# Flamingo block with top-2 experts: the last groups' routing spread over VectorE's gaps, each block's row numbers copied in its own step

**Profile.** One profiled execution on the slowest core, in us unless ns is written; L12 is line 12 of the kernel. 1 busy time (PEld: TensorE's weight loads), 2 busy tenths in 40 slices (PEclk: granted clock), 3 DMA queues, 4 the chain that ended last, 5 costly groups with the idle time before them and its releaser, 6 DMA issues.

```text
span 758.4 us, 23508 instructions
## 1 busy us (share of the span) xinstructions
PE 728.1 (96%) x7980; PEld 605.2 (80%) x7981; DVE 586.2 (77%) x1270; ACT 377.6 (50%) x671; POOL 397.4 (52%) x308
## 2 busy tenths in 40 slices
PE   7999999999999999998899999999999999999994
PEld 6567767767677766776899988999999999999993
DVE  5688879798897989796778778776767677777761
ACT  3686776767677667754344432333333333333331
POOL 5145445767576666674533648444444353444434
PEclk9999999999999999999999999999999999999998
DMA  8552353536282625433888885333333333333322
GB/s 293 161 145 108 140 167 116 180 128 225 77 286 78 231 98 182 153 116 93 254 224 223 228 205 123 53 52 50 49 49 49 50 47 54 49 51 49 51 37 29
DMA packets 93177, 93.88 MB, mean 124 GB/s; under 512 B 59312, under 2 KB 77936, under 8 KB 92720
## 3 DMA queue, kind: packets, MB, share of 16 engines
q1 hardware_dynamic: 31184, 64.97, 25.8%
q0 software_dynamic: 13392, 18.03, 13.7%
q10 hardware_dynamic: 48528, 9.92, 7.6%
HBM read 53.89 MB, written 37.95 MB: 121 GB/s over the span
## 4 chain that ended last, share of the span: by engine, by line
DMA 40%; issue 7%; POOL 3%; PE 1%; ACTq 1%; DVE 1%; ACT 1%; POOLq 0%; DVEq 0%
DMA out<-y,meta 40%; POOL records L1757 2%; POOL out L1751 1%; PE h_ps L1484 0%; ACTq L158 0%; ACT y L1556 0%; ACT hid L1549 0%; PE h_ps L1528 0%; DVE last_stats L1659 0%; DVE ht_l L1629 0%; POOLq L70 0%; ACTq L160 0%; DVE ht_h L1627 0%; ACTq L1535 0%; DVE bx L165 0%
## 5 line engine op out<-in xcount | busy, mean ns | idle before, releaser
L1751 POOL DMA_INDIRECT out<-y,meta x71 | 157.4, 2217 | 198.4 <-DMA out<-y,meta 178.8
L1484 PE MATMUL h_ps<-bx_h,w_now 128*128 128x128 f16 x2272 | 194.7, 219 | 3.0 <-DVE bx_l L1615 1.6
L1497 PE MATMUL pair_ps<-weights,ht_h 128*128 x1136 | 190.7, 273 | 1.9 <-issue 1.3
L1484 PEld LDWEIGHTS h_ps<-bx_h,w_now 128*128 128x128 f16 x2272 | 152.6, 98 | 6.8 <-DVE bx_l L1615 2.6
L1484 PE MATMUL h_ps<-bx_l,w_now 128*128 128x128 f16 x1136 | 156.4, 219 | 0.9 <-issue 0.9
L1497 PE MATMUL pair_ps<-weights,ht_l 128*128 x568 | 154.8, 273 | 0.0
L1497 PEld LDWEIGHTS pair_ps<-weights,ht_h 128*128 128x128 f16 x1136 | 110.2, 97 | 17.9 <-issue 3.4
L1556 ACT ACTIVATE y<-pair_ps,meta 128x256 f32<-128x256 f32 x71 | 33.7, 475 | 172.3 <-DVE meta L1610 114.8
L1306 POOL TENSOR_TENSOR r_l<-r,r_h 128x512 f16<-128x512 f32 x62 | 75.3, 1215 | 73.6 <-ACT r_h L832 71.7
L1627 DVE CAST ht_h<-hid 128x1024 f16<-128x1024 f32 x71 | 50.1, 706 | 81.5 <-ACT hid L1549 76.6
L1549 ACT ACTIVATE hid<-h_ps 128x1024 f32<-128x1024 f32 x71 | 72.7, 1023 | 62.7 <-PE h_ps L1484 59.6
(11 more groups left out here) (250 smaller groups left out, 1235.9 us busy)
## 6 DMA issues: line engine op xcount, KB each, us to landing
stage<-in_w SPq DMA_DIRECT2D x16, 1024.0 KB
w_split<-split SPq DMA_DIRECT2D x14, 1024.0 KB, 6.5
weights<-w_split SPq DMA_DIRECT2D x14, 1024.0 KB
rows<-records ACTq DMA_DIRECT2D x268, 32.0 KB
xin<-in_x SPq DMA_DIRECT2D x7, 512.0 KB, 5.4
x_even<-in_x SPq DMA_DIRECT2D x4, 512.0 KB
x_odd<-in_x SPq DMA_DIRECT2D x4, 512.0 KB
out<-x_even SPq DMA_DIRECT2D x4, 512.0 KB
```

The costliest lines, as they stand in the source:

```text
L1484: last = nc.tensor.matmul(h_ps[r % 2][:, c, :], w1_now[:, r % 2, s, k * F + c * P:k * F + c * P + P], xt[:, r % 2, k, :], start=(j == 0 an ...
L1497: last = nc.tensor.matmul(y_ps[r % 2], ht[:, r % 2, c, :], weights_at(e, s, WN // 2 + c * D, D).rearrange("p o n -> p (o n)"), start=(c == ...
L1751: pool.indirect_dma_start(out, bass.IndirectOffsetOnAxis(meta[:, r, 0:1].bitcast(U32), 0), y[:, r % 2, :], None, compute_op=ALU.add).then_ ...
```

**Timings so far.**

| | before |
|---|---|
| median of 3 runs | 757.85 us (756.53 to 765.16) |
| the profiled execution | 760.15 us, its span 758.4 us |
| granted TensorE clock | 0.995 of full speed |
| TensorE matmuls busy | 728.1 us (96%) |
| VectorE busy | 586.2 us (77%) |
| GpSimd busy | 397.4 us (52%) |
| ScalarE busy | 377.6 us (50%) |

**Computes.**

```python
# x (4, 1024, 256); ctx (4, 64, 256); 16 heads of 64; 8 experts, F = 1024
def xattn(q, k, v, w_qs, w_ks, w_vs, w_proj, b_proj):
    qh = einsum('bld,hdk->hblk', q, w_qs)
    kh = einsum('bld,hdk->hblk', k, w_ks)
    vh = einsum('bld,hdk->hblk', v, w_vs)
    attn = softmax(einsum('hblk,hbmk->hblm', qh, kh), axis=-1)
    out = einsum('hblm,hbmk->hblk', attn, vh) * qh
    out = out.transpose(1, 2, 0, 3).reshape(q.shape[0], q.shape[1], -1)
    return out @ w_proj.T + b_proj

def ffn(x, gate_w, w1, w2):
    xt = x.reshape(-1, D)
    logits = einsum('td,ed->te', xt, gate_w)
    w_topk, sel = top_k(logits, 2)
    w_topk = softmax(w_topk)
    combine = zeros((T, E)).at[arange(T)[:, None], sel].add(w_topk)
    h = silu(einsum('td,edf->tef', xt, w1))
    y = einsum('tef,efd->ted', h, w2)
    return einsum('ted,te->td', y, combine).reshape(x.shape)

x = x + tanh(g_xattn[0]) * xattn(layernorm(x), ctx, ctx, w_qs, w_ks, w_vs, w_proj, b_proj)
x = x + tanh(g_ffn[0]) * ffn(layernorm(x), gate_w, w1, w2)
```

**Change tried.** In attention, `place_rows` moves from the first gap of step 5 to the last gap of step 4. The update of `next_row` (`count_rows`, new) is taken out of `pick_rows` and moves from the third gap of step 5 to the first. After the last group, three parts of the block table move to steps 1, 2 and 3 of the drain, and the turning of the first block's rows stands behind the step's product with q. In the experts, the routing of each of the last two groups, so far done in three bursts between VectorE's steps, is spread over the gaps of steps 6 to 8 (j = 0) and 12 to 14 (j = 1). The row numbers and weights of a block (`copy_meta`) are copied in the block's own step ahead of the split of its hidden values, so far at the end of the step before. 24 blocks in place of 20 are written out ahead of the loop, and one small GpSimd operation (`ln2_rstd_of(1)`) stands a block later.

```diff
-def pick_rows(nc, dve, job_ps, r, s, carry, g):
+def count_rows(nc, dve, job_ps, s, carry, g):
+
     dve.wait_ge(s.route_ops, g * ROUTE + 5)
     nc.vector.tensor_tensor(carry.next_row[:, :], job_ps[:, TG * E:(TG + 1) * E], carry.next_row[:, :], ALU.add).then_inc(s.pos_read, 1)
+
+
+def pick_rows(nc, dve, r, s, g):
+    dve.wait_ge(s.route_ops, g * ROUTE + 5)
     nc.vector.tensor_tensor(r.mask[:, :, :, :], r.pos[:, :, :].unsqueeze(1).broadcast_to([P, 2, TG, E]), r.mask[:, :, :, :],
                             ALU.mult).then_inc(s.route_ops, 1)
...
-            if p == 4 and gap == 1:
-                both_masks(nc, dve, route, routed, g - 2)
+            if p == 4:
+                if gap == 1:
+                    both_masks(nc, dve, route, routed, g - 2)
+                if gap == 4:
+                    place_rows(nc, dve, job_ps, route, routed, carry, g - 2)
             if p == 5:
                 if gap == 1:
-                    place_rows(nc, dve, job_ps, route, routed, carry, g - 2)
+                    count_rows(nc, dve, job_ps, routed, carry, g - 2)
...
                 if gap == 3:
-                    pick_rows(nc, dve, job_ps, route, routed, carry, g - 2)
+                    pick_rows(nc, dve, route, routed, g - 2)
...
+            if p < 5:
+                times_q(n - 5, NP + p - 5)
+            if p in (1, 2, 3):
+                rest_of_table(p + 3)
             if p == 2:
                 dve.wait_ge(carry.rows_in[0], BLOCK_LOADS)
                 turn_rows(nc, carry.xt, carry.rows, 0).then_inc(carry.x_turned, 1)
-            if p < 5:
-                times_q(n - 5, NP + p - 5)
...
-            if p == 3:
-                rest_of_table(4)
...
-                rest_of_table(5)
-        rest_of_table(6)
...
-    HEAD = 5 * RB
+    HEAD = 6 * RB
...
                 x_low(i + 1, (r + 1) % RB)
                 between(i, 2)
+            copy_meta(i, r)
             if isinstance(i, int) and i == 0:
-                copy_meta(0, 0)
...
             split_h(i, r)
             between(i, 3)
-            if there(i + 1):
-                copy_meta(i + 1, (r + 1) % RB)
             between(i, 4)
...
-            if i == 4:
-                turn_logits(nc, dve, job_ps, route, routed, j)
-                best_logits(nc, dve, route, routed, j)
-                best_experts(nc, dve, route, routed, j)
-                choice_masks(nc, dve, route, routed, carry, j)
-            if i == 5:
-                both_masks(nc, dve, route, routed, j)
-            if i == 7:
-                place_rows(nc, dve, job_ps, route, routed, carry, j)
...
-                row_numbers(nc, dve, route, routed, carry, j, slot[j])
...
+            for j in range(2):
+                choose_at = 6 + j * BEHIND
+                if i == choose_at:
+                    if gap == 0:
+                        turn_logits(nc, dve, job_ps, route, routed, j)
+                    if gap == 1:
+                        best_logits(nc, dve, route, routed, j)
+                    if gap == 2:
+                        best_experts(nc, dve, route, routed, j)
+                    if gap == 3:
+                        choice_masks(nc, dve, route, routed, carry, j)
+                if i == choose_at + 1 and gap == 0:
+                    both_masks(nc, dve, route, routed, j)
+                if i == choose_at + 2:
+                    if gap == 0:
+                        place_rows(nc, dve, job_ps, route, routed, carry, j)
+                    if gap == 1:
+                        if j == 1:
+                            dve.wait_ge(carried_in, 16 * LEFT)
+                        record_weights(nc, dve, route, routed, carry, j, rec[j])
+                    if gap == 2:
+                        count_rows(nc, dve, job_ps, routed, carry, j)
+                        pick_rows(nc, dve, route, routed, j)
+                    if gap == 3:
...
+                        row_numbers(nc, dve, route, routed, carry, j, slot[j])
...
-            if j == 0 and i == -1:
-                ln2_rstd_of(0)
-            if j == 1 and i == -2:
-                ln2_rstd_of(1)
+            if i == -1:
+                ln2_rstd_of(j)
```

More of the change, by code:

```diff
@@ L1733, in between @@
         def between(i, gap):
-            if isinstance(i, int) and LATE_AT <= i < LATE_AT + 4:
+            if not isinstance(i, int):
+                return
+            for j in range(2):
[22 more added lines that the diff above has]
+                    if gap == 3:
+                        if j == 1:
+                            dve.wait_ge(routed.pos_read, 2)
+                            nc.vector.tensor_tensor(count1[:, :], carry.next_row[0:1, :], carry.region_start[:, :], ALU.subtract).then_inc(table_ops, 1)
+                            nc.vector.tensor_copy(pad_first[:, :], carry.next_row[0:1, :]).then_inc(pad_slots, 1)
+                        row_numbers(nc, dve, route, routed, carry, j, slot[j])
+            if LATE_AT <= i < LATE_AT + 4:
                 op = 2 + 5 * (i - LATE_AT) + gap
```

**Outcome.** Change in run time: -0.48%.

| | before | after |
|---|---|---|
| median of 21 runs | 760.81 us (755.73 to 765.16) | 756.51 us (754.30 to 760.34) |
| the profiled execution, span | 758.4 us | 756.3 us |
| granted TensorE clock | 0.995 | 0.993 |
| TensorE's first warm-up matmul of the experts | 357.67 us | 353.61 us |
| TensorE's last matmul ends | 748.47 us | 745.72 us |

The ratio of after to before is 0.9952, with a 95% interval of 0.9931 to 0.9973: 3.7 us of 760.8, with an interval of 2.1 to 5.2 us. The median of 757.85 us ahead of the prediction came from three runs; over 21 runs the same kernel lies 3 us higher.

The account below looks back on a forecast made before the run. TensorE was taken to pace attention, and the chain of indirect additions to set the experts' end. Terms of 3.5 + 1.1 + 0.3 = 4.9 us off 757.85 gave about 753.0 us, range 749.5 to 757.0.

Parts of the forecast that it names:

- the start of the sum: Whole kernel: the 757.85 us from which the prediction took its 4.9 us.
- term for the end of attention: End of attention: an earlier block table gives back 0.7 us and perhaps 0.4 us, 1.1 us in the sum.
- five waits of TensorE in attention: Before step 5's input transposes: 4.0 us of waits for VectorE's next_row update, 3 to 4 us expected back, 3.5 counted.
- hardly any other wait: Attention: TensorE has hardly any other wait that could replace those removed, so 3 to 4 us come back.
- a wait of 1.62 us: Experts: TensorE's one wait for VectorE, behind the routing burst; the change should remove it, with 0.3 us counted.
- a chain of indirect additions: Experts: output additions, each started after the previous landed, set the end; the change takes nothing from them.
- a distance of 5.16 us to the next: Late in the experts: additions follow each other at 5.16 us with 4.40 us of landing, close to TensorE's pace.
- Spreading the routing, copy_meta and 24 blocks written out: Experts: spread routing and relaxed copy_meta wait should remove the 1.62 us wait, 0.3 counted; more blocks remove no visible wait.
- The way to a slower kernel: Attention and experts: place_rows waits for position sums, copy_meta delays hidden values; 764 us. Chance of over 1% slower 0.03.

**Why the prediction was right in direction and too large in size.**

- **The steps that failed are the start of the sum and its term for the end of attention.** The prediction took 4.9 us off a start of 757.85 us; over 21 runs that kernel has 760.81 us, so that the measured 756.51 us lie 1.3 us below the start used and 4.3 us below the true one. And of 1.1 us counted for the end of attention, 0.62 us came back.
- **The cause of the gain was named rightly.** The prediction put it at five waits of TensorE in attention, 4.0 us in all, for VectorE's update of `next_row` (the running count of rows per expert), of which 3 to 4 us should come back; 3.5 us went into the sum. With the attention part of the change alone the kernel was 0.57% faster (ratio 0.9943, interval 0.9917 to 0.9969), and with the experts part alone it stayed where it was (0.9998, 0.9981 to 1.0016). A group of attention fell from 41.57 to 40.92 us: 0.65 us of each wait of 0.8 us, 3.25 us in five groups. This is the main cause of the measured 0.48% (ratio 0.9952, interval 0.9931 to 0.9973).
- **The end of attention was mis-sized.** The prediction counted 1.1 us for moving the block table's operations out of the way: 0.7 us for a product with q and 0.4 us for the start of the experts. Both waits did shrink (0.79 us to none, 1.41 to 0.33 us), but 0.62 us came back. In the last group TensorE now waits 0.51 us for the residual of the group before and 0.23 us for GpSimd's low half of the attention result. They follow from a collision: a small operation of the block table on VectorE, so far 0.09 us ahead of a subtraction on GpSimd, now starts 0.01 us after it and ends only when it has ended. It takes 1.22 us in all four traces of kernels with the new attention, and 0.20 or 0.21 us in all seven without. The rest of the difference is not traced. The prediction's sentence that TensorE has hardly any other wait to take the place of those removed was the wrong one here.
- **The experts: the right number, for a reason that stays open.** In the second phase the prediction let 0.3 of a wait of 1.62 us count, because a chain of indirect additions, each behind the one before, would set the end and swallow the rest. That the part is worth nothing was measured (0.9998). The reason was not settled. For the chain speaks the trace of the kernel with the experts part alone: TensorE needed 2.5 us less from the warm-up to its last matmul (388.3 us in place of 390.8 us), and the end came 11.3 us after that matmul in place of 9.9 us. Against it speaks that with VectorE's burst of routing made 4.3 us longer TensorE's last matmul came 3.7 us later, the stretch behind it stayed at 10.1 us and the end moved by 3.1 us; but the interval of 0.8 to 5.4 us doesn't exclude that a part was swallowed. The whole change left TensorE no gain here either: between the warm-up and 500 us its waits are 5.5 us, where the kernel before had 5.1 us (3.5 us of them for nothing that the profile shows) and the kernel with the attention part alone 5.8 us. Of the 5.5 us, 1.46 us lead back to GpSimd's power operation, which the change put behind one more addition, and 0.56 us to a tanh that ScalarE holds behind a y waiting 5.48 us for a landing. That these two come from the new order is argued from one trace; how far each of them would give time back if undone was not tried.
- **What holds the additions behind TensorE in the kernel before** was read wrongly. The prediction took 4.40 us from an addition's start to its landing and a distance of 5.16 us to the next for a chain that its landings pace, close to TensorE's pace. From 478.88 to 744.49 us fifty additions of the kernel before follow each other at 5.312 us, and a block of TensorE's takes 5.31 us: they are held in step. Its timeline shows by what:

```profile
659.29 1.23 DVE L1629 TENSOR_TENSOR ht_l<-hid,ht_h 128x1024 f16<-128x1024 f32 x1
659.77 2.39 POOL L1751 DMA_INDIRECT out<-y,meta  x1 [2.93 <-DMA out<-y,meta]
...
670.10 1.23 DVE L1629 TENSOR_TENSOR ht_l<-hid,ht_h 128x1024 f16<-128x1024 f32 x1
670.79 2.18 POOL L1751 DMA_INDIRECT out<-y,meta  x1 [2.93 <-DMA out<-y,meta]
```

The issue begins inside VectorE's subtraction and ends 1.64 us after it, both times (662.16 less 660.52, 672.97 less 671.33), about the 1.55 us of an issue when VectorE is idle, at 749.98 us. All 49 issues of this kernel between 480 and 742 us begin inside it. With the subtraction cut to an eighth the mean issue fell from 2.36 to 1.74 us, the additions caught up, the stretch behind TensorE's last matmul fell from 9.9 to 6.6 us and the kernel was 0.69% faster (0.9931, 0.9905 to 0.9956). Cutting VectorE's copy of the weights to an eighth in the kernel after left the issue at 2.23 us (2.26 us with the whole copy) and the stretch at 11.2 us (10.6 us).

The kernel after is not held in this way. None of its 50 issues between 480 and 742 us begins inside the subtraction; they begin behind it and take 2.23 us all the same:

```profile
603.58 1.23 DVE L1635 TENSOR_TENSOR ht_l<-hid,ht_h 128x1024 f16<-128x1024 f32 x1
...
605.37 2.33 POOL L1766 DMA_INDIRECT out<-y,meta  x1 [2.98 <-DMA out<-y,meta]
```

What makes its issues long and its stretch 10.6 us was not tried. The Trainium skill ("SBUF — State Buffer", "SBUF: two separate sides", the reading of the diagram) says that VectorE and GpSimd share one pair of ports under an exclusive lock, which VectorE takes in a 2-port mode or, against a GpSimd operation that reads SBUF, with two inputs in SBUF. By that rule the subtraction, with `hid` and `ht_h` both in SBUF, would hold off a GpSimd operation that reads SBUF; the trace agrees, with issues that end 1.64 us after it, if the issue of an indirect DMA is such an operation, which no run here shows.
- **Spreading the routing, copy_meta and 24 blocks written out** were expected to bring 0.3 us together and brought nothing that the runs can tell (0.9998, 0.9981 to 1.0016); they were not run one by one.
- **The start that the sum was taken from was low.** 4.9 us were taken off 757.85 us, the median of three runs, for 753.0 us. Over 21 runs the kernel before has 760.81 us, spread from 755.73 to 765.16 us, and its profiled execution stood at 760.15 us beside the three. From 760.8 us the forecast 4.9 us lead to 755.9 us, where 756.51 us were measured. In the terms themselves 3.25, 0.62 and 0 us make 3.9 us, against 3.7 us by the ratio: the forecast was a quarter too large, though its 4.9 us still lie inside the measured interval of 2.1 to 5.2 us. The absolute time was off by 3.5 us, of which 3.0 us are the start. Three runs of a kernel that spreads over 9 us don't fix a start to better than that.
- **The way to a slower kernel did not come.** VectorE did not wait in `place_rows` in attention: the group got shorter by nearly the whole wait, and neither VectorE's waits there name the row sums nor TensorE's the update of `next_row`. Nor did the copy of the row numbers hold up the split of the hidden values: VectorE waited 3.9 us for landings ahead of it before, in four blocks, and not at all after.

**What to carry to other kernels.**

A wait that a row repeats with the same length in every group (five times 0.8 us) was the safe term of this sum: it came back to four fifths. A wait that stands once, amid slow transfers, is a poor term: behind the same burst it was 1.62 us in one trace and 3.54 us in that of the kernel with the attention part alone. Work that is moved from a burst into the gaps of a step brings its own waits along, so look first at whether its inputs are long there. An operation moved by a tenth of a microsecond can start behind another engine's, as the block table's did, which grew from 0.20 to 1.22 us. And where a chain of GpSimd's DMAs keeps exactly the pace of the blocks while it lags behind them, look for a VectorE instruction in which each issue begins. Take the start of a sum from as many runs as its spread needs.

**What the runs showed of the hardware that was not expected.**

- **VectorE held by GpSimd.** The block table's product of 64 numbers on VectorE took 0.20 or 0.21 us in seven traces, where it started just ahead of a subtraction of 1.15 us on GpSimd (by 0.09 us in the kernel before), and 1.22 us in the four in which it started just after it (by 0.01 us in the kernel after, where it ended 0.08 us behind it).
- **An addition's landing.** The last one of before is issued at 754.35 us and the kernel ends 4.05 us later; a plain write of the same 128 KB, issued at 748.54 us, ended its kernel at 751.5 us, 3.0 us later. GpSimd's issue is 1.55 us of the first and 0.96 us of the second. The Trainium skill ("DMA: Bandwidth & Descriptors", Anatomy of one DMA) fits 2.0 us and bytes over 436,000 for such a transfer, which by an estimate from that page is 2.3 us here, and lays most of it to the receipt of the write. Both measured times, which count from the start of the issue, are longer, and they decide. While weights were loaded, one addition of the kernel after took 6.84 us from its start to its landing (at 366.54 us).
- **The clock after waits and at the start.** With the attention part alone TensorE waited 3.54 us up to 448.03 us. In the stretches of 5 us that followed (busy us and instructions of TensorE, granted clock, DMA share, GB/s) the clock was below full speed and then back:

```profile
445.00:450.00 5.00, 1.97 (x28) 0.91 0.59 113
450.00:455.00 5.00, 5.00 (x48) 0.75 0.87 183
455.00:460.00 5.00, 5.00 (x72) 1.00 0.73 124
```

At 0.75 of full speed, a mixture of the levels 2.4 and 1.2 GHz, the stretch holds 48 matmuls in place of 72. So a long wait can cost more than itself. Its length alone doesn't decide: a wait of 3.00 us in the kernel before with plain writes left the clock at 1.00, but behind one of 2.60 us in the kernel with the shortened subtraction it was 0.66 for a stretch of 5 us, and behind one of 2.38 us in the kernel with the longer burst 0.75. The Trainium skill ("TensorE: Matmul & The Clock Gate", What's actually happening) calls the throttled state the default, which activity lifts; the trace agrees, with 1.97 us of work in the 5 us ahead of the drop. The clock also dips at the start. In the profile of the experts part alone TensorE was busy for 2.86 us from 5 to 10 us, and the clock was 0.69 and 0.62 in the two stretches after; before, it was busy for 4.02 us there and the clock stayed at 1.00. Attention's own code was the same, and the experts began 1.3 us later. A shorter dip, 0.69 and then 0.97 in the kernel after, went without a later start: its experts began at 353.61 us, and at 353.96 us in the kernel after with the short copy, whose clock stayed at 1.00. That such dips are a source of the spread among runs of one kernel is likely, but was not measured.
